# Value projection ahead of the gate projection, the copy of the values ahead of the tanh, and the synapse halves' banks swapped

**Profile.** One profiled execution on the slowest core, in us unless ns is written; L12 is line 12 of the kernel. 1 busy time (PEld: TensorE's weight loads), 2 busy tenths in 40 slices (PEclk: granted clock), 3 DMA queues, 4 the chain that ended last, 5 costly groups with the idle time before them and its releaser, 6 DMA issues.

```text
span 1452.7 us, 30399 instructions
## 1 busy us (share of the span) xinstructions
PE 1352.7 (93%) x10380; PEld 984.5 (68%) x10380; DVE 1261.0 (87%) x1906; ACT 651.3 (45%) x1916; POOL 731.2 (50%) x840
## 2 busy tenths in 40 slices
PE   5776479999999999999999999999999999999996
PEld 3333257777777777777777777777777777777775
DVE  7799798989898989999898999898999989896441
ACT  4365634444444444444444444444444444444352
POOL 3003835564645556465556464554646555646454
PEclk9899699999999999999999999999999999999998
DMA  9150000000000000000000000000000000000000
GB/s 318 68 180 27 7 1 9 1 12 1 11 0 4 7 4 7 4 7 0 11 0 11 0 11 0 4 7 4 7 4 7 0 11 0 7 1 5 2 5 4
DMA packets 20915, 27.87 MB, mean 19 GB/s; under 512 B 2854, under 2 KB 18906, under 8 KB 19852
## 3 DMA queue, kind: packets, MB, share of 16 engines
q1 hardware_dynamic: 20876, 27.36, 5.7%
HBM read 23.16 MB, written 4.19 MB: 19 GB/s over the span
## 4 chain that ended last, share of the span: by engine, by line
DVE 37%; PE 34%; issue 16%; ACT 5%; POOL 4%; DVEq 2%; DMA 0%; POOLq 0%; ACTq 0%; SPq 0%
PE bank L510 29%; DVE zbuf L1132 9%; DVE top L1135 6%; DVE arena L1426 4%; DVE arena L1465 2%; ACT arena L860 2%; DVE arena L1425 1%; PE bank L664 1%; POOL arena L1709 1%; ACT arena L1076 1%; DVE arena L1460 1%; DVE norm L1164 1%; DVE s_qk L1506 1%; DVE arena L1509 1%; DVE arena L1486 1%
## 5 line engine op out<-in xcount | busy, mean ns | idle before, releaser
L510 PE MATMUL bank<-arena 128*128 128x128 f32 (+3 forms) x3072 | 396.1, 284 | 7.1 <-ACT arena L860 4.9
L860 ACT ACTIVATE arena<-bank 128x512 f32<-128x512 f32 (+3 forms) x400 | 229.1, 612 | 379.5 <-PE bank L769 302.5
L510 PE MATMUL bank<-w_f,x_f 128*128 128x512 f16 x1536 | 361.9, 385 | 9.9 <-ACT arena L860 9.6
L510 PEld LDWEIGHTS bank<-arena 128*128 128x128 f32 (+2 forms) x3072 | 327.7, 182 | 49.7 <-issue 20.9
L510 PEld LDWEIGHTS bank<-w_f,x_f 128*128 128x128 f16 x1536 | 144.1, 99 | 178.6 <-ACT arena L860 16.8
L1135 DVE MAX8 top<-zbuf 128x8 f32<-128x1024 f32 x208 | 254.0, 1221 | 10.0 <-DVE zbuf L1132 2.8
L1132 DVE MATCH_REPLACE8 zbuf<-top,zbuf 128x1024 f32<-128x1024 f32 x192 | 232.1, 1209 | 0.2
L1697 POOL TENSOR_TENSOR arena<-arena 128x512 f32<-128x512 f32 x64 | 81.5, 1273 | 247.7 <-DVE arena L1426 247.1
L1679 POOL TENSOR_SCALAR small<-small 128x4 f32<-128x4 f32 x64 | 12.3, 193 | 261.5 <-ACT arena L1050 261.5
L1465 DVE RECIPROCAL arena<-csum 128x256 f32<-128x256 f32 x64 | 111.3, 1739 | 0.0
L1076 ACT ACTIVATE arena<-arena,small 128x64 f32<-128x64 f32 x256 | 85.5, 336 | 41.2 <-DVE small L1511 41.2
(11 more groups left out here) (237 smaller groups left out, 2417.2 us busy)
## 6 DMA issues: line engine op xcount, KB each, us to landing
wo<-in_u SPq DMA_DIRECT2D x4, 512.0 KB, 5.3
x_in<-in_u SPq DMA_DIRECT2D x16, 128.0 KB, 2.0
w_f<-in_wqT SPq DMA_DIRECT2D x2, 1024.0 KB, 6.1
w_f<-in_wvT SPq DMA_DIRECT2D x2, 1024.0 KB, 10.1
xy_scratch<-wo SPq DMA_DIRECT2D x4, 512.0 KB, 10.7
wo<-in_woT SPq DMA_DIRECT2D x1, 2048.0 KB, 8.3
xy_in<-xy_scratch SPq DMA_DIRECT2D x16, 128.0 KB, 2.0
result<-x_in SPq DMA_DIRECT2D x16, 128.0 KB, 1.7
```

The lines of the kernel that those rows point to most:

```text
L510: return pe.matmul(o, lhsT, rhs, start=start, stop=stop)
L860: return act.activation(o, i_, ACT.Copy, scale=scale)
```

**Starting point.**

- time, median of 3: 1457.54 us
- profiled execution, own time: 1454.53 us
- profiled execution, span: 1452.7 us
- granted TensorE clock, mean: 0.982
- busy, share of the span: PE 93%, PEld 68%, DVE 87%, ACT 45%, POOL 50%
- chain of waits, share of the span: DVE 37%, PE 34%, issue 16%, ACT 5%, POOL 4%
- one tile, 716.10 to 793.80 us (77.70 us): PE busy 76.99, PEld 57.91, DVE 71.94, ACT 34.89, POOL 41.83 us
- granted clock in that tile: 1.00

**Task.**

```python
x = L0_attn_u                                   # (2, 1024, 256)
xn = layernorm(x)
x = x + gated_scan(xn) + ffn0(xn)
xn = layernorm(x)
x = x + L1_attn(xn) + ghost_ffn(xn)

# ffn0: synapse product, top 10% of 1024 kept, ternary output weights, layernorm
z = xn @ ternary(W_syn).T + b_syn
thresh = top_k(z, 102)[..., -1:]
hidden = where(z >= thresh, relu(z), 0)
out0 = layernorm(xn + hidden @ ternary(W_out).T + b_out) * gamma + beta

# L1_attn: 16 heads, DK = DV = 128, M = 64 slots
q, k = rope(hs @ Wq.T), rope(hs @ Wk.T)
v = hs @ Wv.T
s = clip(hs @ Ws1.T @ Ws2.T + bs2, -32, 32); es = exp(s); enz = 1 / cumsum(es)
A  = tril(q @ k.T) * DK**-0.5
qv = softmax(enz * (A @ es))
W2 = tril((qv * enz) @ es.T)
o  = W2 @ v
g  = hs @ Wg.T
out = (o * rsqrt(mean(o*o) + EPS) * g_norm_weight * g * sigmoid(g)) @ Wo.T
```

**Change tried.** TensorE projects the values (bank 4) ahead of the gates (bank 7), ScalarE copies the values ahead of the tanh of the gates, and the first half of the synapse product goes to bank 4, so that it waits for `c_v` only and the second half for `v_sg`. In the first step the value projection waits for three low weight parts and the gate projection for the fourth.

```diff
--- before.py
+++ after.py
@@ -59,7 +59,7 @@
 TOP_OF = {2: (0, 7), 3: (7, 15), 0: (15, 23), 1: (23, N_TOP - 1)}
 TOP_FIRST = 8
 TOP0_AT = 27
-Z_BANKS = (7, 4)
+Z_BANKS = (4, 7)
 
 X_SCALE = 512.0
 OG_DOWN = 2.0 ** 17
@@ -516,10 +516,10 @@
                     ins = pe.transpose(bank[:, 5, k * P:(k + 1) * P], xn[:, k * P:(k + 1) * P], ident[:])
                 ins.then_inc(z_t, 1)
 
-            def l0_z(j):
+            def l0_z(j, *halves):
                 reached(pe, z_part, j, 1, 1)
                 reached(pe, z_c, j, 2, 2)
-                for c in range(2):
+                for c in halves:
                     n = 0
                     for s in range(2):
                         for k in range(KD):
@@ -614,7 +614,7 @@
             ins.then_inc(t_lr, 1)
             l0_xnT(0)
             table(4, 5, 6, 7, 8)
-            l0_z(0)
+            l0_z(0, 0, 1)
             table(9, 10)
             reached(pe, z_sb, 0, 2, 2)
             y_back(0, 1, 2, 3)
@@ -634,7 +634,7 @@
             table(*range(2 * LUT + 7, LUT + TOP0_AT))
             pe.wait_ge(z_c, 4)
             l0_hT(0)
-            l0_z(1)
+            l0_z(1, 0, 1)
             table(LUT + TOP0_AT)
             l0_out(0)
             table(*range(LUT + TOP0_AT + 1, 3 * LUT))
@@ -814,27 +814,30 @@
                 if nxt:
 
                     if g == -1:
-                        pe.wait_ge(g_lo, 4)
+                        pe.wait_ge(g_lo, 3)
                         reached(pe, z_sb, 1, 2, 2)
-                    if prv:
-                        unit(pe, c_o, i, g - 1, 1, 5)
-                    project(bank[:, 7, :], 3, n1).then_inc(p_g, 1)
-                    if g == 0 and tile2:
-                        unit(pe, v_s2, i, g - 1)
-                        l0_xnT(i + 2)
                     if now:
                         unit(pe, v_soft, i, g, 1, N_SOFT)
                         unit(pe, v_su, i, g)
                     project(bank[:, 4, :], 2, n1).then_inc(p_v, 1)
+                    if g == 0 and tile2:
+                        unit(pe, v_s2, i, g - 1)
+                        l0_xnT(i + 2)
+                    if g == -1:
+                        pe.wait_ge(g_lo, 4)
+                    if prv:
+                        unit(pe, c_o, i, g - 1, 1, 5)
+                    project(bank[:, 7, :], 3, n1).then_inc(p_g, 1)
                 if g == 1:
                     if tile1:
                         unit(pe, c_o, i, g - 1, 1, 5)
                         unit(pe, v_s2, i, g - 1)
                         l0_hT(i + 1)
                     if tile2:
+                        unit(pe, c_v, i, g + 1)
+                        l0_z(i + 2, 0)
                         unit(pe, v_sg, i, g + 1)
-                        unit(pe, c_v, i, g + 1)
-                        l0_z(i + 2)
+                        l0_z(i + 2, 1)
                     if tile1:
                         unit(pe, v_sc, i, g + 1)
                         l0_out(i + 1)
@@ -1085,14 +1088,14 @@
 
                     unit(act, v_sc, i, g + 1)
                     act.activation(es[:, (g + 1) % 2, :], es[:, (g + 1) % 2, :], ACT.Exp, scale=exp_scale).then_inc(c_es, 1)
+                    unit(act, p_v, i, g + 1)
+                    unit(act, p_s2, i, g - 1)
+                    act.activation(v_sb[:, (g + 1) % 2, :], bank[:, 4, :], ACT.Copy, scale=unscale).then_inc(c_v, 1)
+                    if g == 0 and tile2:
+                        l0_xnT(i + 2)
                     unit(act, p_g, i, g + 1)
                     unit(act, g_osg, i, g - 1)
                     act.activation(sg[:, (g + 1) % 2, :], bank[:, 7, :], ACT.Tanh, scale=half_unscale).then_inc(c_th, 1)
-                    if g == 0 and tile2:
-                        l0_xnT(i + 2)
-                    unit(act, p_v, i, g + 1)
-                    unit(act, p_s2, i, g - 1)
-                    act.activation(v_sb[:, (g + 1) % 2, :], bank[:, 4, :], ACT.Copy, scale=unscale).then_inc(c_v, 1)
                 if g == 1 and tile1:
                     l0_hT(i + 1)
 
```

**Outcome.** The kernel needs nearly the same time, 0.47% less.

| | before | changed |
|---|---|---|
| time, median of 5 | 1457.45 us (1454.19 to 1458.29) | 1449.35 us (1447.48 to 1451.56) |
| profiled execution, span | 1452.7 us | 1445.7 us |
| loop: 14 tile periods between the first and the last transposes of hidden values inside it | 1099.77 us | 1094.12 us |
| usual period of a tile | 78.40 us | 77.97 us |

The ratio is 0.9953, 95% interval 0.9941 to 0.9965: 5 to 9 us faster. The periods are the differences between the starts of the eight transposes in front of the synapse product (line 533), once a tile, in the timelines. The stretch of 77.70 us in the table before is not such a period: it holds 617 of the 625 matmuls. One period in the middle of the loop is about 2.6 us longer in every kernel (80.97 us before, 80.56 us changed), and the usual one is the value that at least ten of the other thirteen have within 0.02 us.

What follows compares the result with a forecast made beforehand. TensorE was taken to set the pace, with only waits changing: three terms sum to 0.25 us a tile, 3.5 us in 14 tiles, cut to 3 us, giving 1454.5 us, range 1450 to 1458.5.

Steps and rivals of the forecast that it cites:

- TensorE sets the pace: Where the change acts, TensorE is busy 76.99 of a tile's 77.70 us, VectorE 71.94 us; only waits can give or take.
- The wait of the projections for the copy of the outputs: Group 1: projections start 0.35 us late behind ScalarE's output copy; value product can start at once, counted as 0.05 us.
- The synapse product was to start 0.1 us earlier: Group 1: with the value copy ahead of the tanh, the synapse product starts about 0.1 us earlier.
- the third term: End of group 2: value copy goes before the tanh's wait for GpSimd's gating, which may give 0.1 us.
- The reduction of 3.5 us to 3 us: Over 14 steady tiles: part of the 3.5 us is lost to timing elsewhere, leaving 3 us.
- The other direction: Group 1: later gate product delays hidden values' low part, losing 0.4 us in each of 14 tiles; slower, chance 0.13.
- The delay of that gate product: Group 1: tanh ends last, near 768.4 us, so VectorE's gate product moves from 767.52 us to 768.5 us.

**Why the forecast had the direction right and the size too small.**

The main cause of the gain is one wait of ScalarE. At the end of group 2 the tanh of the gates waited for GpSimd, whose product still read the gate buffer, and everything behind it on ScalarE waited too: the copies of q and k, and behind them TensorE. With the values copied first, ScalarE has something to do until GpSimd is done. Putting the tanh first again in this one group of the changed kernel made a tile 0.25 us longer (77.97 to 78.22 us); moving the copy ahead in this one group of the kernel before made it 0.25 us shorter (78.40 to 78.15 us, 1452.03 against 1456.27 us); and a third gate buffer, with no order changed, also gave 78.15 us. That is 0.25 of the 0.43 us that a usual tile got shorter. The synapse product, whose first half no longer waits for the gates and starts earlier, gives 0.13 us, and the value projection, which no longer waits for the copy of the outputs, 0.05 us. The 14 periods of the loop got 5.65 us shorter together (1099.77 to 1094.12 us).

Point by point:

- TensorE sets the pace, and only its waits count: right. It is busy for 77.68 and 77.67 us of a period; its idle time fell from 0.72 to 0.31 us.
- The wait of the projections for the copy of the outputs, 0.35 us in sight, was said to be worth 0.05 us, because the transposes behind need VectorE's masked scores anyway: right. With this wait put back into the changed kernel the period grew by 0.05 us (77.97 to 78.02 us). The forecast gave no working for the 0.05 us. The rows leave room for 0.08 us: the transposes started 767.83 - 767.61 = 0.22 us behind the masked scores, and 0.14 us behind them (687.42 against 687.28 us) where they wait for nothing else.
- The synapse product was to start 0.1 us earlier, with the value copy ahead of the tanh: right, and a little more. It starts 0.90 instead of 0.99 us after the transposes, and 0.87 us where both projections wait for the outputs. That kernel, at 78.02 us a tile, against the kernel before with the copy moved ahead in group 2, at 78.15 us, gives 0.13 us for this step.
- **The step that failed** is the third term, the value copy in front of the tanh's wait for GpSimd, put at 0.1 us; it is 0.25 us. The mechanism was right and its size was not. The forecast did not work the 0.1 us out; I took for it the gap between the end of the product, 788.91 us, and the start of the tanh, 789.01 us. But the cost has three parts (from the tile at 710 us): back to back the instruction begins 0.10 us before the end of the exponential, the product ended 0.05 us behind that end (710.51 against 710.46 us), and the tanh began 0.10 us behind the product. The starts, 0.66 us apart with the wait and 0.41 us without, give the same 0.25 us at once, and TensorE's 0.29 us of waiting left room for all of it.
- The reduction of 3.5 us to 3 us for timing elsewhere was not called for: nothing was lost elsewhere in the loop. The median, 1449.35 us, lies just under the low end of 1450 us; by the ratio, 0.9953 of the 1457.54 us before, it is 1450.7 us, just above. The other direction, forecast at 1463 us if VectorE's later gate product held up the hidden values, did not come.
- The delay of that gate product was forecast well (0.7 us behind the start of the transposes, by 768.5 against 767.83 us; measured 0.58 to 0.59 us), and it cost nothing, as VectorE still waits 0.48 us for ScalarE behind it, of 1.36 us before. It would have cost something in another place: with both halves of the synapse product waiting for the gates, the period was 78.45 us, longer than before. The split of the wait, with the half that needs only the values going first, is thus what makes the later tanh free. The split alone, in the old order of ScalarE, was not tried; there the values are ready last, so I expect little from it; that is not shown.

The Trainium skill, "ScalarE: Activation LUTs", section "What ACT_TABLE_LOAD costs", says that activations back to back overlap by about 93 ns. The trace agrees: the exponential takes 0.51 us and the next activation starts 0.41 us after it began, an overlap of 0.10 us. The Trainium skill, "Perfetto Trace Analysis", section "DVE / Act Engine Instruction (TENSOR_ADD, Activation, etc)", says that the next instruction may begin its prefetch once the last one has finished executing, while its results are still being written. An instruction that still waits for a semaphore cannot do so, which fits the 0.66 us against 0.41 us.

Not all of the difference lies in the loop: the two profiled executions differ by 7.0 us, the loop by 5.65 us. The rest is 0.24 us more before it and 1.59 us less behind it. These traces do not let either part be put down to the change.

The stretch behind the loop took 133.7, 133.6 and 133.6 us in three kernels and 131.7 to 132.1 us in four, across all kinds of edits: the two kernels with ScalarE's order changed in one group are among the long ones and the one with the third buffer, which has the same period, among the short. The traces show where the 1.8 us arise: in the last 30 us, where TensorE has little to do and its granted clock falls for a while to the lower of its two levels (0.50, which is 1.2 of 2.4 GHz). In the long ones it was low from 115 to 120 us behind the last transposes (0.50, 0.66 and 0.66), where TensorE was busy for 4.65 to 4.82 of the 5 us; in the four short ones it had fallen in the 10 us before (0.72 to 0.94 in stretches of 5 us) and was back at 1.00. As rows of the windows view, the kernel before and then the one with the third gate buffer:

```profile
1434.01:1439.01 5.00, 4.82 (x29) 4.13 (x30) 0.00 (x0) 1.75 (x3) 0.22 (x2) 0.50 0.00 0
...
1432.41:1437.41 5.00, 4.22 (x44) 3.41 (x44) 0.42 (x1) 2.90 (x10) 1.77 (x4) 1.00 0.00 0
```

In the same 5 us TensorE ran 29 matmuls at the low clock and 44 at the full one.

The stretch before the loop ranges from 219.2 to 224.2 us. Much of this is there before any edited instruction runs: the changed kernel and the three made from it run the same program up to the first transposes of hidden values, and these start at 133.7, 136.6, 137.0 and 135.1 us. The clock differs there too (from 40 to 60 us it was 1.00 in the changed kernel and 0.91 in the three others), though the traces do not show that it is the only cause. In one series of 27 launches of the kernel before, the nine with a mean granted clock of 0.976 to 0.978 took 1456.8 to 1459.6 us and the nine with 0.981 or 0.982 took 1453.4 to 1456.0 us; a second series of 13 launches shows no such order. What makes the clock fall earlier or later stays open. Differences of the whole launch under some 2 us are therefore weak evidence here, which is why the periods, all at the full clock, carry the verdicts. The kernel with both projections waiting for the outputs is the plainest case: its loop is 0.7 us longer than the changed kernel's, while by the ratios (0.9978 against 0.9953) the launch is 3.6 us longer.

**What to carry to other kernels.**

On an engine that runs in program order, look for the instruction that waits on a slow reader of its target buffer (here the tanh, behind GpSimd's read), and put independent work of the same engine in front of it, or give it another buffer; both gave the same 0.25 us. Take the cost of such a wait from the distance of two starts with and without it, not from the gap that the profile shows. And a long wait in sight may be worth little: 0.35 us removed gave 0.05 us, because the step behind it waited for another engine's result, which came no earlier.

**What the runs showed of the hardware that was not expected.**

A wait can cost 0.25 us and not show as one. Before, ScalarE's wait for GpSimd (L1090 <- L1709) is put down with 0.3 us in two cases over 900 us of the loop, though by the starts it cost 0.25 us in each of 11 tiles. The profile counts idle time from the end of the instruction in front, which makes 0.14 to 0.16 us of it, and the view lists nothing under 0.15 us. The waits view of the kernel before, 400 to 1300 us (us in total, times, longest):

```profile
PE bank L510 <- ACT arena L860: 8.1, 22, 1.4
...
ACT arena L1090 <- POOL arena L1709: 0.3, 2, 0.2
```

And of the changed kernel, where the matmuls' waits for ScalarE's copies (8.1 us before) are off the list, 3.5 us are left on the weight loads (16.2 us before), and the wait for the masked scores is new:

```profile
PEld bank L510 <- ACT arena L863: 3.5, 12, 0.5
PE bank L533 <- DVE zbuf L1146: 2.8, 11, 1.0
```

Idle time in sight does not say which step to blame either. The kernel before with the copy first in group 2 has 78.15 - 77.73 = 0.42 us of idle TensorE in a period, the changed kernel with both projections waiting for the outputs 78.02 - 77.58 = 0.44 us, and yet its period is 0.13 us shorter: that gain lies between the starts of two matmul groups, whose ends the profile only models.

The chain of waits moves without the time. The changed kernel stood at PE 70%, DVE 16%, with a period of 77.97 us. With the tanh put back in group 2 it stood at PE 67%, DVE 16%, with a period of 78.22 us; with both projections waiting for the outputs it stood at PE 42%, DVE 36%, with a period of 78.02 us. A tile that is 0.20 us shorter thus has much less of TensorE in its chain. Between the changed kernel and this last one two nearly equal paths swap places for 0.05 us.
